# A two-layer gated kernel on one core: the scan in halves, attention in head pairs, look-ahead of the next batch, and expert blocks of 128 slots

## The diff under test

The expert stage has 127 blocks of 128 slots. A block whose expert is that of the block before loads no weights; three weight buffers are used in turn, and each engine reads the number of the buffer from a table. Products and activations have two buffers. Even blocks are added to `out`, odd ones to a second array `out2`, and one accumulating DMA adds `out2` to `out` at the end. The gather reads the list of slots directly.

In the scan stage ScalarE writes the decay of the first two channel tiles to PSUM and that of the other two to SBUF; VectorE scans them one after the other. B and C have one PSUM bank each in place of two.

In attention a turn is one tile of queries and two neighbouring heads (other rows of the array); the product with V is made for four heads at once (other columns). GpSimd scales both heads. The 16 dca keys are taken out of the turns: one product with a block-diagonal matrix, one softmax and one transposition for all heads of a batch. Output projections of the first tiles run between turns, and projection and convolution of the next batch's scan are done before this batch's end. TensorE gets some matmuls whose result is not used.

```diff
-BLK = 256
-NBLK = 79
+BLK = 128
+NBLK = 127
...
 # expert blocks: weights
+                sp.dma_start(wgu[:, ds1(at)].rearrange("p a k f -> p (a k) f"), w_gu[e], cond=fresh).then_inc(wgu_loaded[u % 4], 16)
...
 # expert blocks: order of TensorE
             def block_pe(s, r, u):
-                before = (s - 1, r - 1 if u == 0 else r, 1 - u)
-                turn_act(*before)
-                up(s, r, u)
-                turn_tokens(s + 1, r if u == 0 else r + 1, 1 - u)
-                down(*before)
+                up(s, u)
+                turn_tokens(s + 1, r + (u + 1) // 4, (u + 1) % 4)
+                down(s - 1, u - 1)
+                turn_act(s, u)
...
 # expert blocks: order of ScalarE and of VectorE
+            def block_act(s, r, u):
+                act.wait_ge(gu_ready, s + 1)
+                ge(act, act_done, s - 1)
+                act.activation(act_s[:, u % 2, :], ps[:, 2 + u % 2, 0:FE], ACT.Silu).then_inc(silu_done, 1)
+                turned(s + 1, u + 1)
+                split_up(s + 2, r + (u + 2) // 4, (u + 2) % 4)
+                turned_act(s, u)
+                scaled(s - 1, r if u else r - 1, (u - 1) % 4)
+                split_down(s + 1, r + (u + 1) // 4, (u + 1) % 4)
...
+                dve.tensor_tensor(act_m[:, u % 2, :], act_s[:, u % 2, :], ps[:, 2 + u % 2, FE:2 * FE], ALU.mult).then_inc(act_done, 1)
+                turned(s + 1, u + 1)
+                split_down(s, u)
+                split_up(s + 2, u)
+                turned_act(s, u)
...
 # expert blocks: results
+            def add(s):
+                if s >= 2:
+                    pool.wait_ge(added[s % 2], 16 * (s // 2))
+                pool.wait_ge(y_done, s + 1)
+                pool.indirect_dma_start((out, out2)[s % 2], bass.IndirectOffsetOnAxis(meta[:, s, 0:1].bitcast(U32), 0), Yb[:, s % 4], None,
+                                        compute_op=ALU.add).then_inc(added[s % 2], 16)
...
+            pool.dma_start(out[0:NT * P, :], out2[0:NT * P, :], accum_op=ALU.add, max_dma_last_dim=8192).then_inc(merged, 16)
...
 # scan, ScalarE
                 for n in range(DS):
+                    if n >= 1:
+                        act.wait_ge(scan_half.sem, scan_half.at(b, n))
+                    for e in range(HALF):
+                        i = act.activation(ps[:, 6 + e, 1:L], delta[:, e, 1:L], ACT.Exp,
+                                           scale=negA[:, e * DS + n:e * DS + n + 1])
+                    i.then_inc(dAp_ready.sem, 1)
                     if n >= 2:
                         act.wait_ge(scan_done.sem, scan_done.at(b, n - 1))
-                    for e in range(KT):
+                    for e in range(HALF, KT):
...
 # scan, VectorE
-                    dve.tensor_tensor_scan(flat(hs[n % 3]), flat(dA[n % 2]), flat(dBu[n % 2]), 0.0, ALU.mult,
-                                           ALU.add).then_inc(scan_done.sem, 1)
+                    dve.tensor_tensor_scan(flat(hs[n % 3][:, 0:HALF]), flat(ps[:, 6:8, :]), flat(dBu[n % 2][:, 0:HALF]), 0.0,
+                                           ALU.mult, ALU.add).then_inc(scan_half.sem, 1)
+                    dve.wait_ge(dA_ready.sem, dA_ready.at(b, n + 1))
+                    dve.tensor_tensor_scan(flat(hs[n % 3][:, HALF:]), flat(dA[n % 2][:, HALF:]), flat(dBu[n % 2][:, HALF:]), 0.0,
+                                           ALU.mult, ALU.add).then_inc(scan_done.sem, 1)
...
 # attention, TensorE: scores and the product with V
                     for q in range(2):
-                        t = 2 * qp + q
-                        i = pe.matmul(ps[:, 2 * (it % 2) + q, :], qk[rows, tile, t * P:(t + 1) * P], qk[rows, KT + tile, :],
-                                      start=True, stop=True)
+                        h = 2 * pair + q
+                        rows = slice(HD * (h % HPT), HD * (h % HPT + 1))
+                        i = pe.matmul(ps[:, 2 * (it % 2) + q, 0:MAIN], qk[rows, tile, t * P:(t + 1) * P],
+                                      qk[rows, KT + tile, 0:MAIN], start=True, stop=True)
...
                     for j in range(LT):
-                        i = pe.matmul(ps[rows, 6 + tile // 2, (tile % 2) * 2 * P:(tile % 2 + 1) * 2 * P],
-                                      Vn[:, j, h * HD:(h + 1) * HD], PT[:, it % 2, :, j * P:(j + 1) * P],
-                                      start=(j == 0), stop=(j == LT - 1))
+                        n = P if j < LT - 1 else MAIN - 3 * P
+                        for i4 in range(HPT):
+                            h = HPT * tile + i4
+                            i = pe.matmul(ps[HD * i4:HD * (i4 + 1), 6 + t % 2, tile * P:(tile + 1) * P],
+                                          Vn[0:n, j, h * HD:(h + 1) * HD], PT[0:n, (2 * w + i4 // 2) % 6, i4 % 2, j * P:(j + 1) * P],
+                                          start=(j == 0), stop=False)
...
 # attention, TensorE: order of the turns and the end of the batch
                 for it in range(NIT):
+                    if it + 3 < NIT:
+                        scores(it + 3)
                     turn(it)
...
+                    if it >= 4 and it % 2 == 0:
+                        weigh(it // 2 - 2)
+                    if it in JOIN_AT:
+                        heads_join(JOIN_AT.index(it))
+                weigh(NIT // 2 - 2)
+                heads_join(2)
+                weigh(NIT // 2 - 1)
+                mixer_in(b, 2)
+                heads_join(3)
...
 # attention, GpSimd
-                    pool.tensor_tensor(Pr[:, s, 1, 0:MAIN], Pr[:, s, 1, 0:MAIN],
-                                       escale[:, s, 1:2].to_broadcast([P, MAIN]), ALU.mult).then_inc(p_final1.sem, 1)
+                    pool.tensor_tensor(Pr[:, s, :, 0:MAIN], Pr[:, s, :, 0:MAIN],
+                                       escale[:, s, :].unsqueeze(2).to_broadcast([P, 2, MAIN]), ALU.mult)\
+                        .then_inc(p_final.sem, 1)
```

More of the change, by code:

```diff
@@ L61 @@
 NVEC = _at
-ENDS, HALF = (0, DS - 2, DS - 1), 2
+HALF = 2
+FILLERS = 4
+DCA_TURN = 2
+JOIN_AT = (15, 23)
 K_THEN_Q = [4, 5, 6, 7, 0, 1, 2, 3]
@@ L190, in program @@
     qk = arena[:, 2:4].rearrange("p a t l -> p (a t) l")
-    sq = arena[:, 4:6].rearrange("p a t l -> p (a t) l")
+    sq = arena[:, 7:9].rearrange("p a t l -> p (a t) l")
     Vn = arena[:, 6]
-    Pr = arena[:, 7].rearrange("p (s q) l -> p s q l", s=2)
-    PT = arena[:, 8].rearrange("p (s q) l -> p s q l", s=2)
+    Pr = arena[:, 0:2].rearrange("p a (s q) l -> p (a s) q l", s=2)
+    PT = arena[:, 7:10].rearrange("p a (s q) l -> p (a s) q l", s=2)
+    ctxrep = arena[:, 6, 0, 0:KC * P].rearrange("p (k g d) -> p k g d", k=KC, g=8)
+    Pd = arena[:, 4, 0:2].rearrange("p a (h k) -> p (a h) k", k=DCA)
+    PdT = arena[:, 4, 2:4]
+    Vbd = arena[:, 5, 0].rearrange("p (a g d) -> p a g d", a=2, g=8)
+    Kbd = arena[:, 5, 1, 0:KT * HPT * DCA].rearrange("p (k j d) -> p k j d", k=KT, j=HPT)
+    nmd, esumd, escaled = (arena[:, 5, 2, LT * H * i:LT * H * (i + 1)] for i in range(3))
     ctxnT = arena[:, 10]
@@ L272, in program @@
     hT_sb = Signal(sem("hT_sb"), LT)
-    h_stored = [Signal(sem(f"h_stored{u}"), 16 * LT) for u in range(2)]
+    h_stored = [sem(f"h_stored{b}") for b in range(B)]
     setup_iota, zero_ready, list_filled = (sem(n) for n in ("setup_iota", "zero_ready", "list_filled"))
@@ L303, in ge, with steps, no_block, half @@
             eng.wait_ge(s, value)
[L305 to L316, removed]
+    def steps(eng, step):
+        last = (NBLK - 4) // 4
+        for s in range(8):
+            step(s, s // 4, s % 4)
+        with eng.Fori(2, last) as r:
+            for u in range(4):
+                step(4 * r + u, r, u)
+        for s in range(4 * last, NBLK):
+            step(s, s // 4, s % 4)
+    def no_block(s):
+        return isinstance(s, int) and not 0 <= s < NBLK
+    def half(r, u):
+        return 2 * r + u // 2
     setup_pool = sem("setup_pool")
+    bias_order, bias_ready = sem("bias_order"), sem("bias_ready")
     setup_act = sem("setup_act")
@@ L386, in _ @@
             sp.wait_ge(zero_ready, 1)
[L387 to L395, removed]
+            sp.dma_start(Hd[NT * P:NT * P + BLK, :], zero_rows).then_inc(zeros_stored, 16)
+            sp.dma_start(out[NT * P:NT * P + BLK, :], zero_rows).then_inc(zeros_stored, 16)
+            for b in range(B):
+                for t in range(LT):
+                    sp.wait_ge(hn_ready.sem, hn_ready.at(b, t + 1))
+                    sp.dma_start(Hd.rearrange("(t p) d -> t p d", p=P)[b * LT + t], hn[b][:, t]).then_inc(h_stored[b], 16)
+            sp.dma_start(out2.rearrange("(t p) d -> p t d", p=P), zero_rows.unsqueeze(1).to_broadcast([P, NT + 1, DM]))\
+                .then_inc(zeros_stored, 16)
             with sp.Fori(0, B) as b:
@@ L515, in _, with gather @@
-            gather(0, 0, 0)
-            gather(1, 1, 0)
-            pool.wait_ge(out_stored, 16 * NT)
-            steps(pool, block_dmas, 0, NBLK - 1)
+            for b in range(B):
+                pool.wait_ge(h_stored[b], 16 * LT)
```

(83 more changed lines are left out.)

721 lines of the change are left out of this document (398 added, 323 removed).

## What the kernel has to compute

```
# 1 selective scan, per batch; the context is its input, layernorm(x) its z
u     = silu(conv4(in_proj_w @ ctx))                 # 512 channels x 512 steps
delta = softplus(dt_proj_w @ dt_lo + b);  A = -exp(A_log)
for t: state = state * exp(delta_t * A) + (delta_t * u_t) * B_t      # 16 states a channel
       y_t   = sum_n state[n] * C_t[n]
y = (y + D * u) * silu(z)
# 2 ternary product: ternary(layernorm(x)) @ (ternary(weight) + variation).T
# 3 attention, 16 heads of 32; keys and values from the context
q, k = per-head layernorm
o = softmax(q k_main) v_main + softmax(q k_dca) v_dca     # 496 main keys, 16 "dca" keys
x = x + gate * (o @ Wo + bo)
# 4 mixture of 32 experts, the best 6 of each of 2048 tokens, and a shared expert
h = layernorm(x); w, e = top6(sigmoid(h @ gate_w)); w = w / sum(w)
y = sum_j w_j * (silu(h @ wg[e_j]) * (h @ wu[e_j])) @ wd[e_j]  +  shared(h)
```

## Baseline

| | |
|---|---|
| time, median of 3 (lowest, highest) | 2856.32 us (2852.97, 2868.47) |
| span of the profiled execution | 2874.6 us |
| PE matmul busy | 2335.7 us, 81%, 8735 instructions |
| PE weight loads busy | 1380.7 us, 48% |
| DVE busy | 1790.1 us, 62% |
| ACT busy | 1118.5 us, 39% |
| POOL busy | 1005.1 us, 35% |
| DMA | 202.94 MB, mean 71 GB/s |

### Its profile

How to read it: one execution, slowest core, us unless ns; L and a number is a source line. 1 busy time by engine, 2 the same in 40 slices (tenths; PEclk the granted TensorE clock), 3 DMA queues, 4 the chain that set the end, 5 groups by cost and what they waited for, 6 DMA issues and landing times.

```text
span 2874.6 us, 30068 instructions
## 1 busy us (share of the span) xinstructions
PE 2335.7 (81%) x8735; PEld 1380.7 (48%) x8740; DVE 1790.1 (62%) x2159; ACT 1118.5 (39%) x2355; POOL 1005.1 (35%) x790
## 2 busy tenths in 40 slices
PE   3668998567999576999665999897688889888886
PEld 1223443223444233444222444643587778787775
DVE  7994564995464897465699456351465556565553
ACT  3332552432453432454332345200354445454443
POOL 1440120350121252021053022047566556655554
PEclk7788898688899677899688899899799999999998
DMA  4000000000000000000000000202588789887876
GB/s 164 0 0 0 8 1 1 0 0 1 8 1 2 0 0 1 10 1 1 1 0 0 0 1 1 106 30 63 148 238 206 204 217 241 210 212 206 209 199 130
DMA packets 68942, 202.94 MB, mean 71 GB/s; under 512 B 11697, under 2 KB 12209, under 8 KB 68194
## 3 DMA queue, kind: packets, MB, share of 16 engines
q0 software_dynamic: 38464, 82.96, 14.3%
q1 hardware_dynamic: 30370, 118.69, 12.0%
HBM read 150.50 MB, written 51.12 MB: 70 GB/s over the span
## 4 chain that ended last, share of the span: by engine, by line
PE 39%; DVE 20%; issue 16%; DMA 15%; POOL 7%; ACT 2%; POOLq 1%; DVEq 0%; ACTq 0%; SPq 0%
DVE arena L1162 14%; DMA out<-region,aidx 12%; PE ps L857 9%; PE ps L880 8%; PE ps L869 5%; POOL listd L476 3%; POOL out L512 3%; DMA region<-Hd,gidx 3%; PE ps L897 2%; PE ps L822 2%; PE ps L800 2%; PE ps L977 1%; PE ps L834 1%; PE ps L828 1%; PE ps L808 1%
## 5 line engine op out<-in xcount | busy, mean ns | idle before, releaser
L782 PE MATMUL ps<-arena,ident 128*128 128x512 f32 x512 | 330.0, 803 | 174.6 <-POOL arena L463 141.9
L463 POOL TENSOR_TENSOR arena<-arena,Cr 128x2048 f32<-128x2048 f32 (+1 forms) x64 | 276.8, 4325 | 527.2 <-DVE arena L1162 527.2
L469 POOL TENSOR_TENSOR arena<-arena,prob_scale 128x496 f32<-128x496 f32 x128 | 129.6, 1012 | 834.5 <-DVE prob_scale L1262 834.5
L1162 DVE TENSOR_TENSOR_SCAN arena<-arena 128x2048 f32<-128x2048 f32 x64 | 407.8, 6372 | 0.0
L977 PE MATMUL ps<-wgup,GTp 128*128 128x384 f32 x1896 | 353.8, 341 | 4.2 <-DVE GTp L1420 4.2
L977 PEld LDWEIGHTS ps<-wgup,GTp 128*128 128x128 f32 x1896 | 330.5, 190 | 4.8 <-DVE GTp L1420 4.8
L512 POOL DMA_INDIRECT out<-region,aidx x158 | 284.1, 1798 | 112.7 <-POOL aidx L506 58.2
L1256 DVE TENSOR_REDUCE nm<-ps 128x2 f32<-128x992 f32 x128 | 152.5, 1191 | 250.4 <-PE ps L857 250.4
L782 PEld LDWEIGHTS ps<-arena,ident 128*128 128x128 f32 x512 | 124.8, 257 | 354.7 <-POOL arena L463 173.0
L857 PE MATMUL ps<-arena 32*128 32x512 f32 x512 | 267.2, 673 | 12.7 <-ACT arena L637 12.7
L977 PE MATMUL ps<-wdnp,aTp 96*128 96x512 f32 x948 | 266.3, 435 | 1.6 <-DVE aTp L1433 1.6
(11 more groups left out here) (234 smaller groups left out, 3653.2 us busy)
## 6 DMA issues: line engine op xcount, KB each, us to landing
region<-in_w_gu SPq DMA_DIRECT2D x79, 768.0 KB, 6.1
region<-in_w_dn SPq DMA_DIRECT2D x79, 384.0 KB, 4.3
Hd<-arena SPq DMA_DIRECT2D x16, 256.0 KB, 5.9
out<-X SPq DMA_DIRECT2D x16, 256.0 KB, 2.0
X<-in_x SPq DMA_DIRECT2D x1, 3072.0 KB
region<-Hd,gidx POOLq DMA_INDIRECT x158, 5.2
out<-region,aidx POOLq DMA_INDIRECT x158, 6.1
ctx<-in_ctxT SPq DMA_DIRECT2D x4, 512.0 KB, 3.5
```

Of the source, the lines that this page charges most:

```text
L463: pool.tensor_tensor(hs[n % 3][:, e:], hs[n % 3][:, e:], Cr[:, n % 2, :].unsqueeze(1).to_broadcast([P, KT - e, L]), ALU.mult).then_inc(hc_ ...
L782: i = pe.matmul(ps[:, e, :], ident[:, :], hs[n % 3][:, e], start=(n == 0), stop=(n == DS - 1))
L1162: dve.tensor_tensor_scan(flat(hs[n % 3]), flat(dA[n % 2]), flat(dBu[n % 2]), 0.0, ALU.mult, ALU.add).then_inc(scan_done.sem, 1)
```

## A guess before measuring

Each stage has its own limit: VectorE paces the scan, TensorE bounds attention. Scan 100, attention 155, look-ahead less dca extras 60 and experts 105 sum to 420 us less: 2435 us, range 2290 to 2590.

## On the chip

The edit saved 15.4% of the run time.

The changed kernel takes 2433.94 us (median of 4 runs, 2396.89 to 2436.54) beside 2854.64 us for the kernel before (4 runs): ratio 0.8464, 95% interval 0.8369 to 0.8560.

What follows compares the result with a forecast made beforehand.

Steps and rivals of the forecast that it cites:

- Attention: Attention turns: TensorE-bound; pairs of heads on other rows and columns overlap, 4.8 to 3.6 us a turn, 155 us less.
- the 20 for the dca keys: Batches: extra work for the dca keys, 20 us taken off the 80 us expected from the look-ahead.
- Scan: Scan stage: first half reading dA from PSUM runs through GpSimd's product; 8.97 to 7.0 us a state, 110 less, 10 to tail.
- The loss that the prediction set aside for more and smaller instructions: Attention turns: more, smaller matmuls and weight loads give back part of the overlap's gain; no separate size given.
- Look-ahead: Batch border: part of the 38 us opening and most of the output projection overlap, 20 us a batch, 80 in all.
- Experts: Expert blocks: half blocks need about 4.5 us of TensorE, ScalarE and VectorE each; 5.5 a block, 700 us, 105 less.
- The last merge: End of the expert stage: the final merge adds about 40 us exposed.
- The way to end slower: Attention stays at 4.8 us, expert blocks take 8.5, 1080 with merge; about 2930 us; chance of slower by over 0.5% 0.05.

## Afterwards

### Why the prediction was right in sum, and which of its steps failed

**The sum.** Foreseen were 420 us less, 315 of them in the four batches and 105 in the experts; the traces have 326 in the batches, 111 in the expert blocks with the tail (131.6 less 20.6) and 4 between, 441 in all, of which 20 are the profiled execution before, longer by that than the median. The time was 2433.94 us against 2435 forecast, range 2290 to 2590. So close a hit is partly luck. The scan gave 125 us in place of 100. Attention with what leads up to it gave about 160 in place of 135 (155 less the 20 for the dca keys), though two output projections had been moved into it. Against that the border between batches gave 40 where 80 were forecast for the look-ahead and the output projection, and most of these 40 are the two projections that moved. Moreover one of the four executions took 2396.89 us, 35 to 40 less than the others.

**The main causes of the outcome.** Four changes, each undone by itself, name them. With the decay of half of the channels written back to SBUF a batch took 32 us more (128 in all). With both heads' scores on the same 32 rows of the array it took 27 more (108). With the product with V ordered head by head it took 22 to 23 more (90). With the additions of the expert blocks in one chain the kernel took 107.6 us more. Undone one at a time these cost 433 us together; they may overlap, so this is no exact division of the 420. Of two other parts left out one at a time, the look-ahead showed no gain, and TensorE's unused products 6.7 us a batch in the traces, which the times do not show.

**Scan: mechanism right, size a little small.** The prediction said that the scan stands still while GpSimd's product of 4.54 us runs, that a first half with its decay in PSUM runs through, and that a state takes 7.0 us. It took 6.77 after 8.97, and the stretch became 31.3 us shorter a batch, 125 in all where 100 were given. The proof is the kernel with that decay back in SBUF and all else left: the first half lasted 4.45 us with two operands in SBUF beside GpSimd's product, against 2.28 with one of them in PSUM, same elements, same waits, and a state took 8.94 us again. The Trainium skill, page "SBUF — State Buffer", section "Who interferes with whom", says that a VectorE instruction with two SBUF inputs contends with a GpSimd instruction that reads SBUF, and that issue order decides who blocks. This case's traces agree: GpSimd's product had started first and had 2.3 us left, and the first half ran 2.17 us longer.

**Attention: mechanism right, turn too long.** The prediction had TensorE as the limit and expected pairs of heads on other rows and columns to overlap, 3.6 us a turn in place of 4.8, 155 us less. At the upper clock a turn takes 2.77. Shown is that the overlap does it: the same score instructions need 1.03 us on two row groups and 1.86 on one; the same 32 instructions of the product with V need 1.01 us when neighbours differ in their columns and 2.39 when they do not. The Trainium skill, page "TensorEngine Tiling (Array Packing)", section "Key Properties", says that different tiles of the array can load weights and multiply in parallel; the trace agrees with these two pairs of numbers. The loss that the prediction set aside for more and smaller instructions did not come. In a later batch the stage became 49.4 us shorter and not 2.0 by 32 turns, 65 us: it now also holds two output projections (4.0 us each) and the scores and one transposition of the dca keys (4.7 and 1.9 us), and it runs at the lower clock for 27 us where it was 24 before.

**The clock, which the prediction left out.** Granted TensorE clock and busy time by stretch in the kernel after:

```profile
290.00:320.00 30.00, 29.17 (x145) 0.50 0.00 1
...
356.00:400.00 44.00, 44.00 (x381) 0.97 0.00 1
690.00:720.00 30.00, 30.00 (x323) 1.00 0.01 1
```

The clock is at its lower level, 1.2 of 2.4 GHz, in the first part of each attention stage. In the third batch it was still 1.00 at the first score, fell some 5 us later, when TensorE had stood idle for 0.9 us, and was back 27 us after that, while TensorE worked without a gap. In the first batch it stayed low for 85 us, though TensorE was busy 67.2 of the 68 us from 290 to 358. At the lower level two turns take 10.3 us in place of 5.54. The first batch gained 30 us less than the others, and 27 of these lie between its first and last score (130.8 us against 104.0).

The long stretch is none that these turns must have. The stretch 310 to 330 us, in the first batch's turns, reads so in the changed kernel and in the one without the look-ahead:

```profile
310.00:330.00 20.00, 20.00 (x115) 0.50 0.00 0
```

```profile
310.00:330.00 20.00, 20.00 (x222) 1.00 0.01 2
```

TensorE is busy throughout in both. The first batch's lower clock lasted 85 us in the changed kernel's trace and 82 with the additions in one chain, but 24 to 31 us in the four other kernels that keep the unused products. The two long ones are the two kernels whose batches are the same instructions. The changed kernel's execution of 2396.89 us had a mean granted clock of 0.896 against 0.880 to 0.884 in the other three, which fits a short stretch, but it has no trace that would show it. So whether the long stretch comes from the kernel's order of work or from the single execution, and what made it long, stays open.

**Look-ahead: the term that failed.** The prediction gave 80 us to the overlap of the next batch's opening and of the output projection. The whole border gained 9.9 us a batch, 40 in all. Two of the four output projections left it, 4.7 us each before; they now stand between turns, where TensorE sets the pace, and cost 4.0 us each there. So by the traces next to nothing was gained by overlap. The look-ahead gained nothing either: with it taken out the ratio to the kernel before was 0.8418 against 0.8464, the same within the intervals. The prediction read from the opening stretch that VectorE works 26 of 38 us and TensorE 19, and took this for work that could slip under the last batch's end; but that end is VectorE's too (addition, statistics), and TensorE's input projection, 7.0 us, stands before the last output projection: with the look-ahead the last addition came 18.4 us after the third tile's output projection, without it 10.0, which used up what was saved behind it. After the last batch the look-ahead is even done for nothing: from its third output tile to the routing transposition it is 26.9 us with it and 18.4 without.

**Experts: right in size, wrong in what held the kernel before.** The prediction took TensorE, busy 9.0 of 10.7 us a block, as the limit and forecast 5.5 us a small block. TensorE's need was right (560.8 us busy in 125 blocks, 4.5 each), as was that ScalarE and VectorE come near it (4.1 to 4.2 each), and 5.36 was measured. But the limit before was the chain of additions, each waiting for the landing of the last. In the kernel before, the chain of work that ended last, followed through the stretch 2060 to 2860 us, consists for 42% of landings of additions, and TensorE waited 107.7 us for gathered rows, whose gathers GpSimd issues in the same queue. With that chain put back into the changed kernel and all else left, a block took 6.21 us, and 108 of the 132 us that the stage had gained were gone. So blocks of half the size, with fewer padded slots and fewer loads, gained only 24 us under a chain. Now the largest waits in the stage are these (us in total, times, longest):

```profile
POOL out L561 <- ACT region L782: 123.9, 77, 12.4
PE ps L1129 <- DVE aTp L1635: 108.5, 89, 4.6
```

GpSimd waits for results instead of landings, and TensorE for VectorE's split of the activations. What fewer weight loads gave by themselves was not tried; the DMA's share of the stretch fell from 0.82 to 0.66, and few waits ended on a weight load (12.7 us of ScalarE's after, none before). The last merge cost 20.6 us more of tail, not 40.

**The way to end slower.** It needed attention without overlap and blocks of 8.5 us; the first is refuted by the scores, 1.03 us on two row groups against 1.86 on one, the second by 5.36 us a block. Its sum was off as well: 8.5 by 127 is 1080 us without the merge, and with the scan's gain alone the time would be about 2990 us, not 2930, which takes in the 60 us of the look-ahead.

### What to carry to other kernels

When VectorE and GpSimd work side by side, count the SBUF inputs of each VectorE instruction and see when it starts within GpSimd's: putting one input into PSUM paid 2.2 us an instruction here, and cutting the instruction in two without that paid nothing. Small products should be ordered so that neighbours use other rows or columns of the array; the order alone was worth 1.4 us in 32 instructions. Before a stage is ascribed to its busiest engine, follow the queue that waits for its own last result: a chain of landings held a stage in which TensorE was busy 86% of the time. Before work is moved ahead, see whether the engines that do it stand idle there: here VectorE and TensorE had to do it before the work that the batch's end waited for, and it gained nothing. And before a difference of some tens of microseconds is ascribed to a change, compare the same stretch in several traces: in one batch the attention stage at the lower clock for 85 us in place of 27 cost 27 us by itself.

### What the runs showed of the hardware that was not expected

A scan over 1024 elements lasted 2.28 us with one operand in PSUM and 2.26 with both in SBUF and GpSimd idle: PSUM as the source cost nothing measurable. Instructions of 128 columns ordered head by head, eight in a row on one column group, cost 75 ns each (2.39 us for 32), against 242 ns for 256 columns in the kernel before (1.94 us for 8), a third with half of the columns. The granted clock was 1.00 in the third batch's scan whether TensorE was busy 53 or 44 of 60 us. Ahead of attention the two differ: with the unused products it was 1.00 up to the first score and fell some 5 us behind it, without them it was 0.50 already in the 5 us ahead of it.
